# A third pair of Strassen jobs in a fused feed-forward, mixing, feed-forward kernel, with its filler work laid out anew

## What was changed

The plain jobs go from 12 to 10 and the Strassen steps from 8 to 12, so that jobs 10 to 15 are three pairs. The mixing moves one job earlier, to the jobs 2 to 9. The down product begins at the same chunk as before, does two chunks at a time from chunk 11 to 18, and from then on follows 3 chunks behind. The fillers in the Strassen part follow a table. The second half of the first pair has normalised rows of its own (`XTRA`), made in job 8, and the x units of the first pair are made in jobs 8 and 9. In the Strassen part ScalarE normalises rows in halves. At the start, one scaling and one butterfly of the down weights go to VectorE, the down weights scaled by 1/2048 go from VectorE to ScalarE, a square is made later, and 8 small matmuls are added.

```diff
-    MIX_JOB = [3, 4, 5, 6, 7, 8, 9, 10]
+    MIX_JOB = [2, 3, 4, 5, 6, 7, 8, 9]
...
-    NJC = 12
+    NJC = 10
     KC = NJC * NC
-    NP = 8
+    NP = 12
+    NS = NP // 4
+    def downs_at(K):
+        if K < LAG:
+            return []
+        return [2 * (K - LAG), 2 * (K - LAG) + 1] if K < 2 * LAG - 3 else [K - 3]
+
+    DOWN_NEXT = KC - 3
+    D_SLOTS = [(0, 1, 1, 1), (0, 1, 0, 1), (0, 1, 0, 1), (0, 1, 0, 1), (0, 1, 1, 1), (1, 1, 1, 1), (1, 1, 1, 1),
+               (1, 1, 1, 1), (1, 1, 1, 1), (1, 1, 0, 1), (0, 1, 0, 1), (0, 1, 0, 1)]
+    EVICT_IN = {4: NJC, 6: NJC + 1, 8: NJC + 2}
...
+        S_OF = [{S1: a[:, 0], S2: a[:, 1], S3: a[:, 2], S4: a[:, 3]} for a in (wb6, wn8, wn8)]
+        xn_of = [xn[:, PREP], xn[:, MIX], xn_x]
...
+        GROUPS = [(2 + 2 * i, 3 + 2 * i) for i in range(NS)]
+        B_KIND = [XTRA] + [MIX] * (NS - 1)
...  TensorE
             x_transposes(HI)
+            warm_up(8)
             w_folds(0)
...
                 if K == LAG:
-                    pe.wait_ge(wdlo_ready, 3 * 4)
-                if K >= LAG:
-                    down(K - LAG)
+                    pe.wait_ge(wdlo_ready, NC)
+                    pe.wait_ge(wd_dn_ready, 4)
+                for K_down in downs_at(K):
+                    down(K_down)
...
                     step_3(UP, v - 1)
-                downs(0 if v == 6 else 1)
+                downs(D_SLOTS[v][0])
                 step_2(GATE, v)
                 if v:
                     step_4(UP, v - 1)
-                downs(1)
+                downs(D_SLOTS[v][1])
                 step_3(GATE, v)
                 step_1(UP, v)
-                downs(0 if v == 3 else 2 if v == 6 else 1)
+                downs(D_SLOTS[v][2])
                 step_4(GATE, v)
                 step_2(UP, v)
-                downs(0 if v < 4 else 1)
+                downs(D_SLOTS[v][3])
...  ScalarE
+            def wd_hi_down(r):
+
+                sc.wait_ge(wdhi_ready, 2 * r + 2)
+                sc.activation(wdn[:, r:NC:4, HI_DN, :], wdn[:, r:NC:4, HI, :], ACT.Copy, scale=1.0 / LO_UP)\
+                  .then_inc(wd_dn_ready, 1)
...
+            def prepare_next(v, place):
+
+                i, q = v // 4 + 1, v % 4
+                if i == NS:
+                    return
+                first, second = range(HT), range(HT, TT)
+                if (q, place) == (0, "copies_up"):
+                    sc.wait_ge(xl_ready, XU * i)
+                    sc.wait_ge(s_ready, 4 * i)
+                    normalise(MIX, B_LN[i], GROUPS[i][1], first)
+                if (q, place) == (1, "copies_gate"):
+                    normalise(MIX, B_LN[i], GROUPS[i][1], second)
+                if (q, place) == (1, "tile"):
+                    normalise(PREP, NJC + i, GROUPS[i][0], first)
+                if (q, place) == (1, "copies_up"):
+                    normalise(PREP, NJC + i, GROUPS[i][0], second)
+                for u in {(2, "copies_gate"): (A22, S1), (2, "tile"): (A11, A12), (2, "copies_up"): (S3, S2),
+                          (3, "copies_gate"): (S4,)}.get((q, place), ()):
+                    x_unit_hi(XU * i + u)
...
-                if c == 3 and j == NJC - 1:
-                    normalise(MIX, NGRP, 5)
-                if j == NJC - 1 and c >= 4:
-                    for u in {4: (A11, A12, A22), 5: (S1, S3), 6: (S2, S4), 7: ()}[c]:
+                if j == NJC - 2 and c == 5:
+                    normalise(XTRA, 0, GROUPS[0][1])
+                if j == NJC - 1:
+                    for u in {1: (A22, S1), 3: (A11, A12, S3), 4: (S2, S4)}.get(c, ()):
                         x_unit_hi(u)
...
                 if K == 0:
                     w_hi(1)
-                    wd_scale(1)
+                if K == 1:
+                    scale_rows(3)
+                    wd_square(0)
...  VectorE
-                dve.tensor_scalar(wdn[:, r:NC:4, HI_DN, :], wdn[:, r:NC:4, HI, :], 1.0 / LO_UP, None, ALU.mult)\
-                   .then_inc(wdlo_ready, 1)
...
                 if K == 0:
                     w_lo(1)
+                    dve.wait_ge(wd_in[1], 16)
+                    dve.tensor_scalar(wds[:, 1, 1], wds[:, 0, 1], cols[:, C_WSD.start + 1:C_WSD.start + 2], None,
+                                      ALU.mult).then_inc(wd_scaled[1], 1)
+                    dve.wait_ge(wd_scaled[1], 1)
+                    wd_butterfly(dve, 0, 1, wd_bfl[1])
...
-                if c == 3 and j >= 2:
-                    evict_down(j - 2)
+                if K == 2 * NC - 1:
+                    evict_down(0)
+                if c == 3 and j >= 2:
+                    evict_down(j - 1)
+                if j == NJC - 1:
+                    for u in {2: (A22, S1), 3: (A11, A12), 4: (S3, S2, S4)}.get(c, ()):
+                        x_unit_lo(dve, u)
```

More of the change, by code:

```diff
@@ L74, in bank_before @@
         return max((k for k in range(K) if bank_of(k) == bank_of(K)), default=None)
-    NJC = 12
+    NJC = 10
     KC = NJC * NC
-    NP = 8
+    NP = 12
[8 more added lines that the diff above has]
+    EVICT_IN = {4: NJC, 6: NJC + 1, 8: NJC + 2}
     NSTEP = 6
     C11, C12, C22, C21 = range(4)
-    A11, A12, A22, S1, S3, S2, S4 = range(7)
+    A22, S1, A11, A12, S3, S2, S4 = range(7)
+    S_MADE = {S1: 1, S3: 2, S2: 3, S4: 4}
     T1, T2, T3, T4 = range(4)
@@ L132, in macaron_kernel @@
         wn = sb("wn", [P, 2, NC, D])
-        mixp, mixu, mixv, mixx = (wn[:, a, TT * b:TT * b + TT, :] for a in range(2) for b in range(2))
+        mixp, mixu, mixv, xn_x = (wn[:, a, TT * b:TT * b + TT, :] for a in range(2) for b in range(2))
         bias = sb("bias", [P, D])
[L135 to L140, removed]
+        stats = sb("stats", [P, 3, TT, 6])
+        mv = sb("mv", [P, 3, TT, 2])
+        ve = sb("ve", [P, 3, TT])
+        nmean = sb("nmean", [P, 3, TT])
+        rstd = sb("rstd", [P, 3, TT])
+        nmr = sb("nmr", [P, 3, TT])
         mhalf = sb("mhalf", [P, TT])
@@ L218, in macaron_kernel, with x_source @@
         sils = [sil[:, i] for i in range(NB)] + [silx[:, :]]
[L220 to L224, removed]
+        XS_OF.append(XS_OF[0])
+        GROUPS = [(2 + 2 * i, 3 + 2 * i) for i in range(NS)]
+        B_KIND = [XTRA] + [MIX] * (NS - 1)
+        B_LN = [0] + [NGRP + i for i in range(NS - 1)]
+        def x_source(i, u):
+            if u in S_OF[i]:
+                return S_OF[i][u].rearrange("p (t k) -> p t k", t=TT)
+            k, half_d = {A11: (PREP, 0), A12: (PREP, 1), A22: (B_KIND[i], 1)}[u]
+            return xn_of[k][:, :, P * half_d:P * half_d + P]
         def w_block(kind, v, name, h):
@@ L283, in macaron_kernel @@
         wdnorm_ready = sem("wdnorm_ready")
-        wd_scaled = sem("wd_scaled")
+        wd_scaled = [sem(f"wd_scaled{b}") for b in range(2)]
         wd_sq = sem("wd_sq")
-        wd_bfl = sem("wd_bfl")
+        wd_bfl = [sem(f"wd_bfl{b}") for b in range(2)]
         wd_T = sem("wd_T")
@@ L419, in _ @@
                 transpose_unit(XU + u)
-            for j in range(NJC - 1, NJ - 1):
+            store(NJC - 1)
+            store(NJC)
+            sp.wait_ge(step4_done[GATE], 4)
+            sp.wait_ge(step4_done[UP], 4)
+            for u in range(XU):
+                transpose_unit(2 * XU + u)
+            for j in range(NJC + 1, NJ - 1):
                 store(j)
@@ L460, in _ @@
             pool.wait_ge(mx_ready, 1)
+            pool.wait_ge(wd_scaled[0], 1)
+            wd_butterfly(pool, 0, 0, wd_bfl[0])
             for b in range(2):
[L462 to L465, removed]
+                pool.wait_ge(wd_bfl[b], 2)
                 pool.wait_ge(wd_sq, b + 1)
-                wd_butterfly(pool, 1, b, wd_bfl)
+                wd_butterfly(pool, 1, b, wd_bfl[b])
             ln_scalars(PREP, 1)
             for b in range(2):
-                pool.wait_ge(wd_bfl, 2 * b + 6)
-                wd_butterfly(pool, 2, b, wd_bfl)
+                pool.wait_ge(wd_bfl[b], 4)
+                wd_butterfly(pool, 2, b, wd_bfl[b])
             pool.wait_ge(consts, 4)
@@ L523, in w_combos, with half_rows, x_first_sum, x_other_sums @@
                         .then_inc(wT_lo, 1)
-            def x_combos(i):
-                pool.wait_ge(x_mix, NGRP)
-                pool.wait_ge(xl_ready, XU * i)
-                pool.wait_ge(xn_ready[PREP], (NJC + i + 1) * TT)
[L530 to L536, removed]
+            def half_rows(k, h):
+                return xn_of[k][:, :, P * h:P * h + P]
+            def x_first_sum(i):
+                if i:
+                    pool.wait_ge(x_mix, NGRP)
+                if i == 2:
+                    pool.wait_ge(xl_ready, XU * i)
+                b = B_KIND[i]
+                pool.wait_ge(xn_ready[b], (B_LN[i] + 1) * TT)
+                pool.tensor_tensor(x_source(i, S1), half_rows(b, 0), half_rows(b, 1), ALU.add).then_inc(s_ready, 1)
+            def x_other_sums(i):
+                pool.wait_ge(xn_ready[PREP], (NJC + i + 1) * TT)
+                pool.tensor_tensor(x_source(i, S3), half_rows(PREP, 0), half_rows(B_KIND[i], 0), ALU.subtract)\
```

(105 more changed lines are left out.)

68 lines of the change are left out of this document (26 added, 42 removed).

## What the kernel has to compute

```python
x = L0_attn_x                                     # (16, 256, 256) float32
x = x + 0.5 * ffn(layernorm(x))
x = x + mix(layernorm(x))
x = x + 0.5 * ffn(layernorm(x))

def ffn(x):                                       # HIDDEN 256, INTER 1024, SCALE 64
    x = fwht(x * SU_ug) / SCALE
    x_up = x @ W_up.T * (Wscale_ug[:INTER] * SCALE)
    x_gate = x @ W_gate.T * (Wscale_ug[INTER:] * SCALE)
    x = silu(x_gate) * x_up
    x = fwht(x * SU_dp) / SCALE
    return x @ W_down.T * (Wscale_dp * SCALE)

def mix(x):                                       # Wr, Wc: triangular decay matrices
    return einsum('bes,st->bet', x, Wr + Wc) + bias
```

## Where the time went without the edit

| what | value |
|---|---|
| time, median of 3 runs | 534.26 us (534.13 to 535.48) |
| profiled execution, its own time | 536.53 us |
| its span | 534.7 us |
| mean granted TensorE clock | 0.994 |
| TensorE busy | 519.4 us (97%), 3150 instructions |
| VectorE busy | 392.6 us (73%), 701 |
| ScalarE busy | 261.2 us (49%), 457 |
| GpSimd busy | 185.0 us (35%), 193 |
| chain that ended last, by engine | PE 82%, DVE 8%, ACT 5%, issue 3% |

### Profiler output for the unedited kernel

The page is one execution under the profiler, slowest core; times in us unless marked ns, Lnnn a source line. Parts: engine busy times, 40 slices in busy tenths (PEclk is TensorE's granted clock), DMA queues, the critical chain, the costliest instruction groups (busy, mean ns, idle before and its releaser), DMA issues.

```text
span 534.7 us, 8324 instructions
## 1 busy us (share of the span) xinstructions
PE 519.4 (97%) x3150; PEld 312.8 (58%) x3150; DVE 392.6 (73%) x701; ACT 261.2 (49%) x457; POOL 185.0 (35%) x193
## 2 busy tenths in 40 slices
PE   7989989999999999999999999999989899999997
PEld 5434456556565655656565565656555455666586
DVE  8757775737887969888796988879674667565552
ACT  3786653455345363534536353453643976445510
POOL 1876783734324151432415143242501451000000
PEclk9889999999999999999999999999999999999999
DMA  8802020110202011020201102030170044001012
GB/s 257 334 1 40 0 25 16 21 21 1 40 0 40 2 20 21 2 39 2 40 0 21 21 0 42 0 80 1 47 131 28 14 80 98 1 2 39 1 40 80
DMA packets 45041, 22.06 MB, mean 41 GB/s; under 512 B 38828, under 2 KB 41672, under 8 KB 45000
## 3 DMA queue, kind: packets, MB, share of 16 engines
q1 hardware_dynamic: 45000, 21.52, 16.4%
HBM read 7.88 MB, written 4.19 MB: 23 GB/s over the span
## 4 chain that ended last, share of the span: by engine, by line
PE 82%; DVE 8%; ACT 5%; issue 3%; DMA 1%; POOL 1%; SPq 0%; ACTq 0%; DVEq 0%; POOLq 0%
PE Dn L691 24%; PE G L674 14%; PE U L674 13%; PE T L674 11%; PE U L715 5%; PE G L715 5%; PE T L715 4%; DVE a L1213 2%; ACT xn L816 2%; PE T L691 1%; PE G L691 1%; PE Dn L708 1%; DVE wn L1271 1%; ACT sil L996 1%; DVE stats L1098 1%
## 5 line engine op out<-in xcount | busy, mean ns | idle before, releaser
L691 PE MATMUL Dn<-wdn,act 128*128 128x256 f16 x1272 | 156.2, 273 | 3.0 <-DVE wdn L1093 2.4
L944 ACT ACTIVATE act<-a 128x512 f16<-128x512 f32 x116 | 73.1, 630 | 167.7 <-DVE a L1213 156.8
L691 PEld LDWEIGHTS Dn<-wdn,act 128*128 128x128 f16 x1272 | 124.3, 98 | 40.4 <-DVE wdn L1093 2.9
L674 PE MATMUL G<-xT,wug 128*128 128x512 f16 x402 | 99.3, 383 | 0.0
L1218 DVE SCALAR_TENSOR_TENSOR act<-act,a 128x512 f16<-128x512 f16 x116 | 97.7, 843 | 0.1
L674 PE MATMUL U<-xT,wug 128*128 128x512 f16 x402 | 97.7, 379 | 0.0
L1213 DVE SCALAR_TENSOR_TENSOR a<-U,beta,sil 128x512 f32<-128x512 f32 x67 | 49.9, 745 | 54.1 <-ACT sil L996 29.0
L674 PE MATMUL T<-xT,wug 128*128 128x512 f16 x348 | 79.8, 379 | 0.0
L674 PEld LDWEIGHTS U<-xT,wug 128*128 128x128 f16 x402 | 39.4, 98 | 47.5 <-DVE a L1213 0.3
L674 PEld LDWEIGHTS G<-xT,wug 128*128 128x128 f16 x402 | 39.3, 99 | 37.4 <-issue 3.7
L996 ACT ACTIVATE sil<-G,sug 128x512 f32<-128x512 f32 x67 | 45.4, 678 | 22.1 <-PE G L674 22.1
(11 more groups left out here) (206 smaller groups left out, 629.7 us busy)
## 6 DMA issues: line engine op xcount, KB each, us to landing
xs<-in_L_attn_x_dram SPq DMA_DIRECT2D x7, 512.0 KB, 11.2
out_dram<-xs SPq DMA_DIRECT2D x14, 256.0 KB, 2.1
wn<-in_L_ffn_W_up_dram SPq DMA_DIRECT2D x4, 256.0 KB, 4.7
wn<-in_L_ffn_W_gate_dram SPq DMA_DIRECT2D x4, 256.0 KB, 4.9
wds<-in_L_ffn_W_down_dram SPq DMA_DIRECT2D x2, 512.0 KB, 7.4
xs<-in_L_attn_x_dram SPq DMA_DIRECT2D x2, 256.0 KB, 3.0
out_dram<-xs SPq DMA_DIRECT2D x4, 128.0 KB, 1.9
xT<-xhl SPq DMA_TRANSPOSE x23, 3.0
```

The lines of the kernel that those rows point to most:

```text
L674: mm = pe.matmul(banks[bank_of(K)][:, :], wug[:, kind, w, kb, c * P:(c + 1) * P], xT[:, fs, h, :, kb, :], start=(n == 0), stop=(n == 5))
L691: mm = pe.matmul(into[t // 2][:, (t % 2) * D:(t % 2 + 1) * D], acts[SLOT_OF[K]][:, a, t * P:(t + 1) * P], wdn[:, c, w, :], start=(c == 0 a ...
L944: sc.activation(acts[SLOT_OF[K]][:, HI], a32[:, N % NB, :], ACT.Copy, scale=1.0 / LO_UP)\
```

## Measured

The kernel now needs 1.7% more time.

The kernel became slower. It took 543.91 us (median of 5 runs, 543.59 to 545.5); the kernel before took 535.25 us beside it (5 runs, 534.13 to 536.19). The ratio is 1.0172, with a 95% interval of 1.015 to 1.0195. The forecast was 527.1 us.

What follows compares the result with a forecast made beforehand. The prediction took the kernel to be bound by TensorE where the change acts. Columns, gaps, start and thin fillers summed as 534.3 - 5.2 - 3 - 1 + 2 = 527.1 us, with a range of 524.0 to 530.8.

Steps and rivals of the forecast that it cites:

- The kernel is bound by TensorE where the change acts: Steady job: TensorE busy all 30.00 us of a 30 us window, VectorE 25.38, ScalarE 13.81; fewer columns or gaps gain time.
- The shorter distance of three chunks should not wait: Down product three chunks behind: no new waits expected, as VectorE has 4.6 us spare in 30.
- The forecast of the slower side: Thinly filled Strassen steps and last plain job: ScalarE or VectorE late, 1.5 us in ten places, about 540 us; chance 0.04.
- Columns: Gate and up: one more Strassen pair saves 24 matmuls of 512 columns, so 5.2 us leave TensorE.
- Start: Start's chain: a 1.14 us scaling and 1.05 us square of ScalarE move aside, counted as 1 us gained.
- three gaps of 5.4 us: TensorE's waits before first down product (2.4 us), at first Strassen job (1.6) and later for ScalarE's copy (1.4); 3 us back.
- Thin fillers: Middle Strassen pairs: two fillers a step expose copies and sums; six steps at 0.3 to 0.5 us, 2 us cost.
- The rival of the short distance: Follow-up theory: three-chunk distance causes the waits; a fourth chunk would give about 536 us or less; no chance given.

## Review

### Why the prediction was wrong

The kernel took 543.9 us where 527.1 us were forecast. The main cause of the loss: VectorE's queue came late to the places where TensorE needs an eviction of the down product, because GpSimd's work stretched VectorE's instructions and, at job 1, held ScalarE up. With GpSimd's part of the mixing cut to 8 of 256 columns the kernel took 530.9 us in place of 543.9; with only GpSimd's sums for the Strassen weights cut, 538.1 us; with these sums and the mixing of the last two mixed groups (jobs 8 and 9) cut, on GpSimd and on VectorE, 528.7 us.

- **"The kernel is bound by TensorE where the change acts", and "The shorter distance of three chunks should not wait: VectorE has 4.6 us spare in 30". This is the step that failed: it put the new waits for VectorE at nothing.** The spare time was read from a steady job. The change acts in job 1, into which it puts both of GpSimd's rounds of weight sums (one stood in job 2 before) and the first eviction, and in jobs 8 and 9, where the mixing now meets the preparation of x. Where job 8 ends and job 9 begins VectorE is busy for 12.00 of 12 us, and for 5.00 of 5 us round the wait at the end of job 1. TensorE waited 3.71 us in job 1 and 4.56 us in job 9 for an eviction, where the kernel before had one such wait of 0.47 us, and ran below full clock after both, which cost 3.4 us more in the profiled run.
- **That VectorE's instructions keep their durations.** This was taken silently. The low half of the activation, which reads two SBUF tensors, takes 0.68 us alone, and 2.83 us beside GpSimd's bias addition, which the change moved behind the first weighting and made in place. In the kernel before, GpSimd's second weighting caught one low half of a steady job already (2.42 us); the change catches more of them, and the mean went from 843 to 1008 ns. With the bias addition put back alone the kernel took 539.3 us, 4.6 us less.
- **The forecast of the slower side** named the last plain job, "which now both mixes and prepares x", and priced it at 15 us of waits in ten places, with a chance of 0.04. The place was right for one of the two long waits, and its time of about 540 us was near. But the waits stood in a few places and not in ten, job 1 was not named, and the chance was far too low.
- **Columns: 5.2 us less.** Nothing speaks against it. The kernel before with only the start of the change has 3166 matmuls in its trace, the whole change 3142, 24 fewer, and a chunk kept its 3.9 us.
- **Start: 1 us, and most of the 2.4 us wait for the down weights.** The direction and roughly the size held: with the start alone the kernel took 3.7 us less, and that wait is 1.5 us there and 0.6 us in the change.
- **3 us back from three gaps of 5.4 us.** Mis-sized: the gaps became 0.6, 2.2 and twice 0.5 us, which is 3.8, so 1.6 us came back. The wait for the transposed unit went, but ScalarE's first Strassen copy now stands behind the last plain chunk. VectorE reaches that chunk late, behind an addition of the mixing (1.21 us) and instructions that GpSimd stretched. With GpSimd's mixing cut the addition stays whole and the wait is gone.
- **Thin fillers: 2 us.** A little low. From the first Strassen product to the last matmul the change needs 5.3 us more than its work explains; without the 2.2 us at the first step that is 3.1 us. Two waits of down fillers for VectorE's low half in the first pair, 1.04 and 1.36 us, are most of it. With the weight sums and the last mixing cut, this part took 181.5 us against 178.3 us by the work, 3.2 us.
- **The rival of the short distance** was tested: with a distance of four chunks in place of three the kernel took 542.6 us, 1.3 us less, and both long waits stayed (3.72 and 5.05 us).

What stays open: at the end of job 1, how much is ScalarE's wait for the sums and how much the stretched low half; in job 9, how much the preparation of x adds by itself, since only the mixing was cut. The cuts show what takes the loss away, and not how much of GpSimd's load the change added: the kernel before with the same cuts was not run.

### What to carry to other kernels

Before work is moved closer together, look at VectorE in the very chunks where it will stand, and not in a steady job. The kernel fixes the order of VectorE's queue, so spare time elsewhere in it doesn't help an eviction that is late here. Count a VectorE instruction that reads two SBUF tensors at its duration beside GpSimd (here 2.4 to 2.8 us for 0.68), wherever GpSimd will be reading SBUF, and put GpSimd's work beside instructions that read PSUM. And a part that stands by itself should be timed by itself: the kernel before with only the start of this change takes 530.6 us, 13 us less than the whole change.

### What the runs showed of the hardware

- The slowing is a block, not a sharing: a 0.68 us instruction of VectorE ended 0.55 us after GpSimd's in two cases of a steady job, whatever remained of GpSimd's (2.83 and 2.41 us in all). The 2.42 us in the kernel before end 0.55 us after GpSimd's weighting too (238.18 against 237.63 us).
- The same wait of TensorE was followed by a lower clock in one run and not in another. After 3.71 us of waiting at the end of job 1, 24 down matmuls took 4.37 us at a granted clock of 0.66 over 5 us. With GpSimd's mixing cut, the wait was 3.73 us at the same place, and 24 took 2.78 us at full clock, as they did with the bias addition put back, after 3.72 us. What decides it stays open:

```profile
87.00:92.00 5.00, 5.00 (x36) 3.42 (x37) 2.10 (x2) 1.32 (x2) 4.84 (x5) 1.00 0.01 3
```

- The clock also spreads the times of one kernel: with the bias put back, the ten runs went from 536.8 us at a mean granted clock of 0.997 to 539.7 us at 0.990. The Trainium skill, "TensorE: Matmul & The Clock Gate", section "Part 1: The HAM clock gate (the "warmup" mystery)", describes an idle state at 1.2 GHz and a busy one at 2.4 GHz, set by how busy the array has been; the windows of 0.50 and 1.00 agree with the two levels.
